# Writing out 100 expert tiles on every engine where a loop of four tiles stood

## The chip, the cores and the metric

The kernel runs on one core of a Trainium2 chip. The core has five engines that run side by side and meet only at semaphores: TensorE (PE in the profile, PEld for its weight loads), VectorE (DVE), ScalarE (ACT), GpSimd (POOL) and SyncE (SP), which here issues DMA transfers. Each engine has a sequencer that goes through the engine's own instruction list in order, waits on semaphores, works on registers, takes branches, and hands the rest to the engine. The metric is device time in microseconds (us) of one execution; less is better.

## The reference

The input x has 8 sequences of 1024 tokens with 256 features, all float32. Each token is normalised, and two branches work on the result:

```
xn = layernorm(x)
s  = attention(xn)           # 16 heads of 16, rotary, bias by distance, causal, softmax
g  = silu(moe(xn))           # 8 experts, the 2 best of each token
     # per expert: (silu(h @ gate.T) * (h @ up.T)) @ down.T, weighted and summed
out = x + s * g
```

## The kernel before

The program has a phase that normalises and routes the tokens, a phase for experts and attention, and a short last phase that multiplies the branches.

Routing puts each token's row into a queue of its expert in DRAM (`queue_x`, in the code `xs`), each queue padded to whole tiles of 128 rows. That makes NX = 136 tiles. A table in SBUF, `tile_table` (in the code `tab`), holds for each tile the row where it starts and the number of its expert; both are known only when the kernel runs, so the engines read them into registers (`value_load`, TENSOR_LOAD in the profile).

The change lies in the expert stage. Tile t goes this way, and five engines work on several tiles at once:

- SP, `load_tile`: waits until TensorE has transposed tile t-4 (the buffer `ffn_x` has four places), reads the start row into a register, issues the DMA `ffn_x<-queue_x` (L817). `store_tile`: waits until VectorE has copied an output, issues `tiles_y<-ffn_y` (L821). SP's `tile` loads tile t, then stores tile t-5.
- TensorE, `tile`: `transpose_x` of tile t+1 (L986, after a wait for that tile's load), then `gate_up` of tile t with that expert's weights (L994, after `expert` has read the expert's number, L1018), `transpose_h` of tile t-1 (L1004), `down` of tile t-2 (L1012).
- ScalarE copies the transposed tiles out of PSUM (L1277, L1290) and takes the tanh (L1283). VectorE multiplies (L1162, L1165) and copies the output (L1173). L1162 runs once a tile, so its starts are a clock of the stage.

Of the 136 tiles, the first TB = 100 are plain. The last TAIL = 36 carry parts of attention's start (a list `fill`) between them and were written out already. Of the 100, tiles 0 to 7 were written out, and tiles 8 to 99 were 23 rounds of a loop over four tiles (`Fori`) on TensorE, VectorE and ScalarE. SP has the same rounds in two loops, one behind the other. In the first, of 16 rounds (tiles 8 to 71, L837), each round ends with `load_tables`: two DMAs that bring one head's bias tables for attention (`att_bias<-bias_rows`, L805, and `att_biasT<-bias_rows`, L808). The second, of 7 rounds (tiles 72 to 99, L841), has tiles alone. Within a loop, addresses and semaphore values that depend on the round are worked out in registers ahead of the instruction that uses them.

```python
            with sp.Fori(2, H + 2) as i:
                for j in range(U):
                    tile(i, j)
                load_tables(i - 2)
```

TensorE waits for all the tables at tile TB (L1023). Behind the 136 tiles come 32 units of attention, written out on every engine.

Of the kernel before, what the change touches and what calls it, by code (L numbers as in the profile page):

```python
# [29 lines left out]
H, HD = 16, 16  # L30
# [436 lines left out]
def phase_c(nc, x, cst, att, ffn, early, frow_dram, xT_dram, ctx_dram, slots_dram, dl_dram, unused, xs, ys, tab, gate_dram):  # L467
# [4 lines left out]
    with ExitStack() as ctx:  # L472
# [6 lines left out]
        U = 4  # L479
# [175 lines left out]
        def plan(u):  # L655
# [9 lines left out]
            for n in range(len(OWN) + 1):  # L665
# [8 lines left out]
                if n == GATE_AT:  # L674
# [5 lines left out]
        TB = NX - TAIL  # L680
        fill = [(at, -3, ("ring", it)) for at, it in zip((0, 0, 1, 1), PROJ)]
# [9 lines left out]
                   (19, -1, ("stack", 0)), (21, -1, ("stack", 1)), (23, -1, ("stack", 2)), (35, -1, ("m",))]  # L691
        plans = {u: plan(u) for u in range(NU)}
        plans.update({u: [st for _, w, st in fill if w == u] for u in range(START, 0)})
        ring_seq = [(u, st[1]) for u in range(START, NU) for st in plans[u] if st[0] == "ring"]
        first_no = {u: next((n for n, (w, _) in enumerate(ring_seq) if w == u), len(ring_seq))
                    for u in range(START, NU)}
        assert [(u, st[1]) for _, u, st in fill if st[0] == "ring"] == ring_seq[:first_no[0]]

        def ring_no(u, r):
# [19 lines left out]
        def fixed(t):  # L719
            return isinstance(t, int)  # L720

        def tiles(eng, body, step, todo):

            for t in range(2 * U):
                body(t // U, t % U)
            with eng.Fori(2, TB // U) as i:
                for j in range(U):
                    body(i, j)
            r = {u: 0 for u in range(START, 0)}
            for k in range(TAIL):  # L730
                body((TB + k) // U, k % U)
                for at, u, st in todo:
                    if at != k:
                        continue
                    if st[0] == "ring":
                        st = (*st, r[u])
                        r[u] += 1
                    step(u, 0, u % NG, st)
# [8 lines left out]
        def _(sp):  # L747
# [55 lines left out]
            def load_tables(h):  # L803

                sp.dma_start(bias[:, bass.ds(h, 1), :].rearrange("p o r -> p (o r)"),  # L805
                             skewed[bass.ds(2 * h, 1), :, 0:WB].rearrange("o p r -> (o p) r")
                             ).then_inc(att["loaded"], 16)
                sp.dma_start(biasT[:, bass.ds(h + 1, 1), :].rearrange("p o r -> p (o r)"),  # L808
                             skewed[bass.ds(2 * h + 1, 1), :, 0:2 * P].rearrange("o p r -> (o p) r")
                             ).then_inc(att["loaded"], 16)  # L810

            def load_tile(i, j):
                t = i * U + j
                if not fixed(t) or t >= U:
                    sp.wait_ge(fxT_psum, t - U + 1)
                row = nc.sync.value_load(tab[0:1, 0, bass.ds(t, 1)], min_val=0, max_val=NROW - P)
                sp.dma_start(fx[:, j, :], xs[bass.ds(row, P), :]).then_inc(fx_loaded[j], 16)  # L817

            def store_tile(t, j):
                sp.wait_ge(fy_ready, t + 1)  # L820
                sp.dma_start(ys[bass.ds(t * P, P), :], fy[:, j % U, :]).then_inc(fy_stored[j % U], 16)  # L821

            def tile(i, j):
                load_tile(i, j)
                store_tile(i * U + j - 5, j - 5)
# [8 lines left out]
            load_tile(1, 0)  # L834
            for j in range(1, U):
                tile(1, j)
            with sp.Fori(2, H + 2) as i:  # L837
                for j in range(U):
                    tile(i, j)
                load_tables(i - 2)  # L840
            with sp.Fori(H + 2, TB // U) as i:  # L841
                for j in range(U):
                    tile(i, j)
            for k in range(TAIL):
                tile((TB + k) // U, k % U)
                for at, u, st in fill_sp:
# [21 lines left out]
        def _(pe):  # L868
# [111 lines left out]
            def transpose_x(i, jj):  # L980
                t, j = i * U + jj, jj % U
                pe.wait_ge(fx_loaded[j], (i + jj // U) * 16 + 16)
                if not fixed(t) or t >= 1:
                    pe.wait_ge(fxT_ready, t)
                for k in range(KD):
                    ins = M.transpose(xt_ps[:, k * P:(k + 1) * P], fx[:, j, k * P:(k + 1) * P], ident[:])  # L986
                ins.then_inc(fxT_psum, 1)
# [19 lines left out]
            def down(t, j, e):  # L1007
                pe.wait_ge(fhT_ready, t + 1)
                if not fixed(t) or t >= 1:
                    pe.wait_ge(fy_ready, t)  # L1010
                for k in range(KD):
                    ins = M.matmul(y_ps, fhT[:, j % 2, k, :],  # L1012
                                   wd[:, bass.ds(e, 1), k, :].rearrange("p o n -> p (o n)"),
                                   start=(k == 0), stop=(k == KD - 1))
                ins.then_inc(fy_psum, 1)

            def expert(t):
                return nc.tensor.value_load(tab[0:1, 1, bass.ds(t, 1)], min_val=0, max_val=E - 1)  # L1018
# [16 lines left out]

            pe.wait_ge(ffn["loaded"], 16 * 2 * E)
            transpose_x(0, 0)
            tiles(pe, tile, step, fill)
            down(NX - 2, (NX - 2) % U, expert(NX - 2))
            transpose_h(NX - 1, (NX - 1) % U)  # L1040
            down(NX - 1, (NX - 1) % U, expert(NX - 1))
# [5 lines left out]
        def _(v):  # L1047
# [120 lines left out]
            def copy_y(i, jj):  # L1168
                t, j = i * U + jj, jj % U
                v.wait_ge(fy_psum, t + 1)  # L1170
                if not fixed(t) or t >= U:
                    v.wait_ge(fy_stored[j], (i + jj // U) * 16)
                V.tensor_copy(fy[:, j, :], y_ps).then_inc(fy_ready, 1)  # L1173
# [18 lines left out]
            def body(u, i, j):  # L1192
                for st in steps(u):
                    step(u, i, j, st)

            tiles(v, tile, step, fill)
            copy_y(NX // U, -2)
            copy_y(NX // U, -1)
            run(body)
# [3 lines left out]
        def _(act):  # L1203
# [69 lines left out]
            def copy_x(t, j):  # L1273
                act.wait_ge(fxT_psum, t + 1)
                if not fixed(t) or t >= 2:
                    act.wait_ge(fgu_psum, t - 1)
                nc.scalar.copy(fxT[:, j % 2].rearrange("p k s -> p (k s)"), xt_ps).then_inc(fxT_ready, 1)  # L1277
# [8 lines left out]
            def copy_h(t, j):  # L1286
                act.wait_ge(fhT_psum, t + 1)
                if not fixed(t) or t >= 2:
                    act.wait_ge(fy_psum, t - 1)
                nc.scalar.copy(fhT[:, j % 2].rearrange("p k s -> p (k s)"), ht_ps).then_inc(fhT_ready, 1)  # L1290
# [14 lines left out]
                    step(u, i, j, st)  # L1305

            copy_x(0, 0)
            tiles(act, tile, step, fill)
            copy_h(NX - 1, (NX - 1) % U)
            run(body)  # L1310
            copy_o(NU - 1)
# [386 lines left out]
```

## Time and profile before

| | us |
|---|---|
| median of 3 runs | 2064.91 (2062.67 to 2068.27) |
| the profiled execution | 2056.92 |
| its span, first to last instruction | 2055.1 |
| expert tiles, from the first to the last load | 222.3 to 677.7 |
| of these, SP's first loop (VectorE's clock at tiles 8 to 72) | 256.83 to 464.39 |
| SP's second loop (tiles 72 to 100) | 464.39 to 548.92 |

The profiled execution is 7.99 us below the median of the timed runs. The profile lists engine instructions with start, duration and the idle time ahead of each, and what ended it. Times in it count from the first instruction. "SPq" is a DMA issue by SP's sequencer.

### The profile page before, as it was taken

How to read it: one execution, taken by the hardware profiler on the slowest of the kernel's cores; microseconds unless marked ns; L12 is line 12 of the kernel's file. 1: busy time of each engine (PE TensorE's matmuls, PEld its weight loads, DVE VectorE, ACT ScalarE, POOL GpSimd, SP SyncE). 2: the span in 40 equal slices, each digit the busy share in tenths (PEclk: the TensorE clock that was granted, in tenths of full speed). 3: DMA queues.
4: the chain of work that ended last, by engine and by line, in shares of the span. 5: the costliest groups of instructions: out<-in, count | busy, mean ns of one | idle time of the engine just before them, and what ended most of it. 6: DMA issues, size and time to landing. Idle time of an engine off the chain costs nothing. (4 is left out here: it accounts for less than half of the span.)

```text
span 2055.1 us, 35763 instructions
## 1 busy us (share of the span) xinstructions
PE 1737.8 (85%) x10133; PEld 922.9 (45%) x10134; DVE 1493.1 (73%) x4709; ACT 1056.9 (51%) x2307; POOL 894.1 (44%) x886
## 2 busy tenths in 40 slices
PE   4451599999999998998998899899899889989777
PEld 3341355556665444444444344344344434443265
DVE  6565133333356799899899999989988998999555
ACT  1110233333342466766766776766676666666622
POOL 3776400000121265566566556555656655563200
PEclk7555799999999999999999999999999999999889
DMA  5775333332244333443453363454344344433379
GB/s 192 257 278 196 118 102 100 100 102 87 77 98 96 73 76 74 72 84 66 70 94 58 68 103 53 73 94 63 68 91 71 58 88 75 61 68 58 114 256 322
DMA packets 191715, 218.60 MB, mean 106 GB/s; under 512 B 60567, under 2 KB 154010, under 8 KB 189516
## 3 DMA queue, kind: packets, MB, share of 16 engines
q1 hardware_dynamic: 178892, 182.68, 39.9%
q0 software_dynamic: 12672, 34.10, 5.1%
q8 instruction: 72, 1.18, 0.3%
q14 instruction: 79, 0.65, 0.1%
HBM read 95.70 MB, written 76.69 MB: 84 GB/s over the span
## 5 line engine op out<-in xcount | busy, mean ns | idle before, releaser
L1236 ACT ACTIVATE late_prob<-c_ps 128x512 f32<-128x512 f32 (+2 forms) x1248 | 646.9, 567 | 230.6 <-DVE c_ps L1136 206.7
L1136 DVE TENSOR_TENSOR c_ps<-c_ps,att_bias 128x240 f32<-128x240 f32 (+2 forms) x896 | 380.5, 438 | 108.6 <-PE c_ps L933 97.1
L1106 DVE CUSTOM_DVE_ANT_1 c_ps<-c_ps,att_biasT 128x512 f32<-128x512 f32 x600 | 408.4, 707 | 10.3 <-PE c_ps L912 7.7
L946 PE MATMUL c_ps<-late_prob,c_vst 128*32 128x512 f32 (+3 forms) x3072 | 329.8, 501 | 45.6 <-ACT late_prob L1236 43.8
L994 PE MATMUL c_ps<-ffn_wgu,ffn_xT 128*128 x544 | 261.8, 604 | 11.0 <-ACT ffn_xT L1277 10.6
L1338 POOL TENSOR_TENSOR c_ra<-c_qkf,att_cos 128x512 f32<-128x512 f32 x64 | 81.6, 1275 | 410.7 <-ACT c_qkf L1210 410.5
L1162 DVE SCALAR_TENSOR_TENSOR ffn_th<-ffn_th,c_ps 128x256 f32<-128x256 f32 x136 | 57.3, 421 | 269.2 <-ACT ffn_th L1283 269.2
L933 PE MATMUL c_ps<-early_qst,early_kst 99*128 99x512 bf16 (+3 forms) x768 | 217.0, 333 | 17.9 <-ACT late_prob L1236 12.4
L1111 DVE TENSOR_REDUCE c_mp<-c_ps 128x1 f32<-128x384 f32 (+3 forms) x352 | 217.1, 632 | 0.0
L912 PE MATMUL c_ps<-early_kst,early_qst 96*128 96x512 bf16 (+3 forms) x768 | 199.5, 329 | 8.1 <-DVE c_mp L1106 7.3
L894 PE MATMUL c_ps<-att_wqkv,att_xT 128*128 128x192 f32 x1024 | 187.0, 325 | 0.0
L894 PEld LDWEIGHTS c_ps<-att_wqkv,att_xT 128*128 128x128 f32 x1024 | 173.2, 189 | 13.2
L1106 DVE CUSTOM_DVE_ANT_0 c_ps<-c_ps,att_biasT 128x256 f32<-128x256 f32 (+2 forms) x424 | 163.9, 430 | 3.4 <-PE c_ps L912 2.4
L1352 POOL TENSOR_TENSOR c_rest<-c_rest,c_part 128x512 f32<-128x512 f32 x64 | 74.1, 1158 | 206.7 <-ACT c_rest L1219 206.7
L238 POOL DMA_INDIRECT queue_x<-a_xn,a_slot x128 | 125.2, 978 | 80.6 <-issue 41.4
L1283 ACT ACTIVATE ffn_th<-c_ps 128x256 f32<-128x256 f32 x136 | 52.2, 384 | 199.1 <-PE c_ps L994 199.0
L933 PEld LDWEIGHTS c_ps<-early_qst,early_kst 99*128 99x128 bf16 x768 | 66.7, 97 | 195.7 <-ACT late_prob L1236 106.7
L1372 POOL DMA_INDIRECT late_y<-tiles_y,c_row_now x128 | 123.5, 965 | 59.0 <-issue 33.0
L1106 DVE DVE_READ_ACCUMULATOR2_ANT c_mp<- 128x1 f32 x1024 | 143.3, 140 | 0.0
L1012 PE MATMUL c_ps<-ffn_wd,ffn_hT 128*128 x544 | 140.1, 380 | 1.4 <-DVE ffn_y L1173 0.8
L994 PEld LDWEIGHTS c_ps<-ffn_wgu,ffn_xT 128*128 128x128 f32 x544 | 93.9, 193 | 82.5 <-issue 82.4
L946 PEld LDWEIGHTS c_ps<-late_prob,c_vst 128*32 128x32 f32 x3072 | 60.7, 108 | 152.1 <-ACT late_prob L1236 90.5
(151 smaller groups left out, 2667.4 us busy)
## 6 DMA issues: line engine op xcount, KB each, us to landing
ffn_x<-queue_x SPq DMA_DIRECT2D x136, 128.0 KB, 2.1
tiles_y<-ffn_y SPq DMA_DIRECT2D x136, 128.0 KB, 1.7
early_qst<-c_part SPq DMA_DIRECT2D x96, 128.0 KB, 4.4
early_kst<-c_part SPq DMA_DIRECT2D x96, 128.0 KB, 5.6
a_xb<-in_x SPq DMA_DIRECT2D x8, 1024.0 KB, 6.3
xT<-a_xT SPq DMA_DIRECT2D x8, 1024.0 KB, 11.9
att_xT<-xT SPq DMA_DIRECT2D x8, 1024.0 KB, 5.7
gate<-late_z SPq DMA_DIRECT2D x32, 256.0 KB, 2.4
```

The lines of the kernel that those rows point to most:

```text
L238: nc.gpsimd.indirect_dma_start(xs[:, :], bass.IndirectOffsetOnAxis(ap=slot[:, j, c * T + t:c * T + t + 1], axis=0), xn[:, j, t, :], None). ...
L894: ins = M.matmul(bank[:, t * 256:t * 256 + 3 * G * HD], xT[:, k, (2 * p + t) * P:(2 * p + t + 1) * P], wqkv[:, k, j, :], start=(k == 0), s ...
L912: ins = M.matmul(bank[:, c:c + keys], qst[j % NG][0:KROWS, h, qt * P:(qt + 1) * P], kst[j % NG][0:KROWS, h, k0:k0 + keys], start=True, sto ...
L933: ins = M.matmul(st_ps[q % NS][:, at:at + e - c], kst[j][0:KROWS + MROWS, h, kt * P:(kt + 1) * P], qst[j][0:KROWS + MROWS, h, kt * P + c:k ...
L946: ins = M.matmul(o_ps[32 * h:32 * h + 32, c0:c1], vst[:, g, kt, h, :], prob[:, (kt * G + h) % PS, c0 - kt * P:c1 - kt * P], start=(kt == 0 ...
L994: ins = M.matmul(gu_ps[:, j % 2, :], fxT[:, j % 2, k, :], wgu[:, bass.ds(e, 1), k, :].rearrange("p o n -> p (o n)"), start=(k == 0), stop= ...
L1012: ins = M.matmul(y_ps, fhT[:, j % 2, k, :], wd[:, bass.ds(e, 1), k, :].rearrange("p o n -> p (o n)"), start=(k == 0), stop=(k == KD - 1))
L1106: ins = V.tensor_tensor_reduce(out=scores, in0=scores, in1=table, scale=1.0, scalar=LOWEST, op0=ALU.add, op1=ALU.max, accum_out=out[:, h, ...
L1111: ins = V.tensor_reduce(out[:, :, 1], bank, AX.X, ALU.max)
L1136: V.tensor_tensor(near, near, bias[:, j * G + h:j * G + h + per, 0:w], ALU.add).then_inc(biased, 1)
L1236: nc.scalar.activation(prob[:, at:at + per, c:e], st_ps[q % NS][:, 0:per * (e - c)].rearrange("p (h k) -> p h k", h=per), ACT.Exp).then_in ...
L1372: nc.gpsimd.indirect_dma_start(y[:, c, t, :], None, ys[:, :], bass.IndirectOffsetOnAxis(ap=row_now[:, c, t:t + 1], axis=0)).then_inc(y_loa ...
```

## The change

The loops of the 100 plain tiles are gone. `tiles` calls each engine's body for t = 0 to 99 with plain numbers, and SP calls `tile(i, j)` for the same rounds, with `load_tables` behind each of the first 16, as before. The work of the engines, its order and the semaphores are the same. Each row, register sum and semaphore value that depended on the round is a constant now; the start row and the expert of a tile still come from the table.

```diff
-        def tiles(eng, body, step, todo):
+        def tiles(body, step, todo):
 
-            for t in range(2 * U):
+            for t in range(TB):
                 body(t // U, t % U)
-            with eng.Fori(2, TB // U) as i:
-                for j in range(U):
-                    body(i, j)
...
-            with sp.Fori(2, H + 2) as i:
+            for i in range(2, TB // U):
                 for j in range(U):
                     tile(i, j)
-                load_tables(i - 2)
-            with sp.Fori(H + 2, TB // U) as i:
-                for j in range(U):
-                    tile(i, j)
+                if i < H + 2:
+                    load_tables(i - 2)
...
-            tiles(pe, tile, step, fill)
+            tiles(tile, step, fill)
```

The calls of `tiles` on VectorE and ScalarE change like TensorE's.

The first place is SP at the end of a round of its first loop. Before, after the last output store of a round (ISA is a register instruction):

```order
L821 ISA
L821 DMA tiles_y<-ffn_y 128x256
L805 ISA x2
L805 DMA att_bias<-bias_rows 128x240
L808 ISA x2
L808 DMA att_biasT<-bias_rows 128x256
L837 REGISTER_ALU
L837 COMPARE_AND_BRANCH
```

From there SP goes back to the head of the loop, where the next round's first tile is loaded:

```order
L837 ISA
L816 ISA
L816 TENSOR_LOAD tile_table
L816 ISA x2
L817 ISA
L817 DMA ffn_x<-queue_x 128x256
```

Now, at the same place on SP (L818 is the store, L802 and L805 the tables, L813 and L814 the load):

```order
L818 DMA tiles_y<-ffn_y 128x256
L802 DMA att_bias<-bias_rows 128x240
L805 DMA att_biasT<-bias_rows 128x256
L813 TENSOR_LOAD tile_table
L813 ISA x2
L814 ISA
L814 DMA ffn_x<-queue_x 128x256
```

The two table DMAs still stand between the store and the next load. Of the twelve other instructions between store and load, eight are gone (four for the tables' addresses, the loop's count, branch and head, one ahead of the load's wait), and the four that fetch the row from the table stay. The one ahead of the store's own wait is gone too.

The second place is TensorE in the last tile of a round, where the next round's first tile is transposed. Before:

```order
L982 ISA
L984 REGISTER_ALU
L986 MATMUL c_ps<-att_ident,ffn_x 128x128 x2
L1018 ISA
L1018 TENSOR_LOAD tile_table
L1018 ISA x2
L994 ISA
L994 MATMUL c_ps<-ffn_wgu,ffn_xT 128x512
```

Now, the same step in any of the 100 tiles (L981 is the transpose, L1013 the expert's number, L989 the gate and up product):

```order
L981 MATMUL c_ps<-att_ident,ffn_x 128x128 x2
L1013 TENSOR_LOAD tile_table
L1013 ISA x2
L989 ISA
L989 MATMUL c_ps<-ffn_wgu,ffn_xT 128x512
```

Three register instructions are gone; the read of the expert's number still stands between the transposes and the product.

## Rows read from the trace of the kernel before

**Rows 1.** Windows by SP's loops: start:end, length, busy us (instructions), clock, DMA share, GB/s.

```profile
256.80:464.30 207.50, 198.60 (x769) 118.56 (x768) 75.19 (x192) 65.20 (x193) 0.00 (x0) 1.00 0.34 101
464.30:548.90 84.60, 84.60 (x337) 52.19 (x337) 32.89 (x84) 28.63 (x86) 0.00 (x0) 1.00 0.28 87
```

**Rows 2.** Timeline of VectorE: start, duration, instruction, idle time before and its releaser.

```profile
244.66 0.42 DVE L1162 SCALAR_TENSOR_TENSOR ffn_th<-ffn_th,c_ps 128x256 f32<-128x256 f32 x1 [1.81 <-ACT ffn_th L1283]
...
253.73 0.42 DVE L1162 SCALAR_TENSOR_TENSOR ffn_th<-ffn_th,c_ps 128x256 f32<-128x256 f32 x1 [1.81 <-ACT ffn_th L1283]
...
256.83 0.42 DVE L1162 SCALAR_TENSOR_TENSOR ffn_th<-ffn_th,c_ps 128x256 f32<-128x256 f32 x1 [1.89 <-ACT ffn_th L1283]
...
311.66 0.42 DVE L1162 SCALAR_TENSOR_TENSOR ffn_th<-ffn_th,c_ps 128x256 f32<-128x256 f32 x1 [1.73 <-ACT ffn_th L1283]
...
314.68 0.42 DVE L1162 SCALAR_TENSOR_TENSOR ffn_th<-ffn_th,c_ps 128x256 f32<-128x256 f32 x1 [1.81 <-ACT ffn_th L1283]
...
318.55 0.42 DVE L1162 SCALAR_TENSOR_TENSOR ffn_th<-ffn_th,c_ps 128x256 f32<-128x256 f32 x1 [2.66 <-ACT ffn_th L1283]
...
464.39 0.42 DVE L1162 SCALAR_TENSOR_TENSOR ffn_th<-ffn_th,c_ps 128x256 f32<-128x256 f32 x1 [1.89 <-ACT ffn_th L1283]
...
548.92 0.42 DVE L1162 SCALAR_TENSOR_TENSOR ffn_th<-ffn_th,c_ps 128x256 f32<-128x256 f32 x1 [1.81 <-ACT ffn_th L1283]
```

**Rows 3.** Waits between 256.8 and 464.3: total us, times, longest.

```profile
PE c_ps L994 <- ACT ffn_xT L1277: 8.8, 16, 0.6
```

**Rows 4.** Timeline of TensorE's weight loads around two stalls, tiles 3 and 27.

```profile
238.36 0.20 PEld L986 LDWEIGHTS c_ps<-att_ident,ffn_x 128*128 128x128 f32 x2 [2.76 <-DMA ffn_x<-queue_x]
239.20 0.30 PEld L994 LDWEIGHTS c_ps<-ffn_wgu,ffn_xT 128*128 128x128 f32 x2 [0.65 <-issue]
...
315.11 0.20 PEld L986 LDWEIGHTS c_ps<-att_ident,ffn_x 128*128 128x128 f32 x2 [0.20 <-issue]
316.11 0.30 PEld L994 LDWEIGHTS c_ps<-ffn_wgu,ffn_xT 128*128 128x128 f32 x2 [0.80 <-issue]
```

**Rows 5.** Timeline of SP's DMA issues: first loop, second loop, written-out tiles.

```profile
310.10 0.35 SPq L821 DMA_DIRECT2D tiles_y<-ffn_y  x1
310.76 0.34 SPq L805 DMA_DIRECT2D att_bias<-bias_rows  x1
311.43 0.34 SPq L808 DMA_DIRECT2D att_biasT<-bias_rows  x1
312.95 0.35 SPq L817 DMA_DIRECT2D ffn_x<-queue_x  x1
...
489.95 0.35 SPq L821 DMA_DIRECT2D tiles_y<-ffn_y  x1
491.64 0.35 SPq L817 DMA_DIRECT2D ffn_x<-queue_x  x1
...
544.11 0.35 SPq L821 DMA_DIRECT2D tiles_y<-ffn_y  x1
545.22 0.34 SPq L817 DMA_DIRECT2D ffn_x<-queue_x  x1
...
578.75 0.34 SPq L821 DMA_DIRECT2D tiles_y<-ffn_y  x1
579.14 2.01 SPq L760 DMA_DIRECT2D early_qst<-c_part  x3
```

**Rows 6.** From L817's and L808's sources, 256 to 464: us from issue to landing.

```profile
DMA to landing us min/median/max: 1.9/2.0/2.2
...
DMA to landing us min/median/max: 2.2/2.3/2.4
```

**Rows 7.** VectorE's output copies just ahead of two of SP's stores.

```profile
309.51 0.41 DVE L1173 COPY ffn_y<-c_ps 128x256 f32<-128x256 f32 x1
...
543.67 0.41 DVE L1173 COPY ffn_y<-c_ps 128x256 f32<-128x256 f32 x1
```

**Rows 8.** Windows and instruction DMA of attention, 700 to 2030 (columns as in Rows 1).

```profile
700.00:2030.00 1330.00, 1186.58 (x7826) 560.14 (x7825) 1159.11 (x3592) 875.42 (x1800) 710.87 (x700) 0.98 0.46 88
...
q8 instruction: 61, 1.00, 0.4%
```

More of the change, by code:

```diff
@@ L1194, in body @@
                     step(u, i, j, st)
-            tiles(v, tile, step, fill)
+            tiles(tile, step, fill)
             copy_y(NX // U, -2)
@@ L1307, in _ @@
             copy_x(0, 0)
-            tiles(act, tile, step, fill)
+            tiles(tile, step, fill)
             copy_h(NX - 1, (NX - 1) % U)
```

## The prediction

> **What bounds the kernel now.** I read the windows first, cut at the ends of SP's two loops. In both, TensorE runs at the full granted clock (1.00, its 2.4 GHz level), and POOL does nothing. In the second stretch TensorE is busy 84.60 of 84.60 us: nothing there can be won except by less TensorE work. In the first it is busy 198.60 of 207.50 us [rows 1]. The reader is to see that the two stretches do the same tile work and differ by idle time on TensorE alone.
>
> Next I used VectorE's L1162, which runs once a tile, as a clock. The 64 tiles of the first stretch take 464.39 - 256.83 = 207.56 us, or 3.24 each. The 28 of the second take 548.92 - 464.39 = 84.53 us, or 3.02 each. The written-out tiles 4 to 7 also step by 3.02: three steps in 253.73 - 244.66 = 9.07 us [rows 2]. So a loop round as such costs nothing: the seven rounds of the second stretch have the same branches on TensorE, VectorE and ScalarE and keep the pace of written-out code. What is lost is lost in the 16 rounds with bias tables. Within one of these, the step from 311.66 to 314.68 is 3.02 and the next, to 318.55, is 3.87 [rows 2]. There is one long step in each round: the table of waits lists L994 held up 16 times [rows 3].
>
> That table names ScalarE's copy as releaser, and the name misleads. L994 of tile 27 needs the copy of x tile 27, made a step earlier; the copy named is that of tile 28. The weight loads tell what happens: the two L986 loads (the transposes of x tile 28) come at 315.11 after a wait, and L994 follows only at 316.11, 1.00 us later, with no data outstanding [rows 4]. Between the two stands the read of the expert's number into a register. TensorE's sequencer goes in order: while it waits for the x tile it can't read ahead, and the read, else hidden behind the earlier products, lies bare.
>
> Why is that x tile late? SP's issues show it. Tile 28's load goes out at 312.95 and takes 2.0 us to land [rows 5, 6], so it is there at about 314.95, just ahead of 315.11. It went out 2.85 us after the store ahead of it (310.10). In the second loop the same place takes 491.64 - 489.95 = 1.69 us and in written-out code 545.22 - 544.11 = 1.11 us [rows 5]. The two table DMAs with their address sums and the loop's branch push it back, and landing itself is no slower than elsewhere (1.9 to 2.2 us over all 64 loads) [rows 6]. So the bound of the first stretch is TensorE with one SP delay a round on top.
>
> **The change part by part.**
>
> *What the late loads cost now.* At 3.02 us a tile, 64 tiles take 193.28 us. The loss is 207.56 - 193.28 = 14.28 us, or 0.89 a round.
>
> *How much earlier the load goes out.* The part that stays on SP, the table read and the load, takes 1.11 us in written-out code. Each table DMA now has a fixed address. What such an issue takes is bounded by two rows: 0.39 us from a store to the next written-out DMA (578.75 to 579.14), and 0.67 for one of three in a row (2.01 / 3), which is also what a table takes now with its address sums (310.76 to 311.43) [rows 5]. I take 0.39: those three carry attention's stacks, and the tables' own issue lasts 0.34 like the store's. Then store to load takes 1.11 + 2 x 0.39 = 1.89 us in place of 2.85, or 0.96 less; at 0.67 it is 2.45, or 0.40 less. The store goes out earlier as well: the output copy ends at 309.92 and the store follows 0.18 later, but in written-out code 0.03 later (544.08 to 544.11) [rows 5, 7]. That adds 0.15. The load leaves 1.11 us earlier, at the least 0.55.
>
> *How much earlier it has to be.* L994 must come 0.89 us earlier. From the transposes' weight load to L994 takes 1.00 us in the loop, but 0.84 in the written-out tile 3, whose x tile was late too (238.36 to 239.20) [rows 4]. If that holds, 0.89 - 0.16 = 0.73 is enough; if not, 0.89. The 1.11 covers both, so all 16 stalls go: -14.3 us. The next thing late is nothing but TensorE's own work, at 3.02 us a tile.
>
> *What if the load leaves less early.* With 0.55 against 0.73, 0.18 us a round stays, 2.9 us in all. If x lands like the second table, 2.3 us in place of 2.0 [rows 6], since it now follows closer behind the tables, the remainder is 0.48 and 7.7 us stay. If the step to L994 also keeps its 1.00, it is 0.64, and 10.2 us stay. So the gain lies between 4.1 and 14.3.
>
> *Branches and register sums of the other engines, and SP's second loop.* Costed at nothing: 3.02 us a tile with them and without [rows 2]. What hides them is TensorE's queue of products, during which the sequencers run ahead. Bare, SP's branch with its sums would cost 1.69 - 1.11 = 0.58 us a round, 4.1 us over the seven rounds; nothing of that is there to be won.
>
> *More code.* 88 tiles' instructions are added to each of four engines. TensorE runs 1537 / 64 = 24 products and weight loads a tile [rows 1], with some 12 register and wait instructions, 36 in all. In attention, written out before too, (7826 + 7825) / 61 = 257 of its instructions go on one packet of the instruction queue q8 [rows 8]; so the 88 tiles bring 88 x 36 / 257 = 12 more packets, one in about 21.6 us. In attention one comes in 1330 / 61 = 21.8 us [rows 8]. The price of one lies between nothing, if it is fetched ahead, and about 3.4 us, if TensorE stands still for a DMA's 2.0 us and the packet's own time (0.4% of 16 engines over 1330 us, shared by 61, is 1.4 us) [rows 6, 8]. I take nothing, as the pace is that of attention, where TensorE is still busy 1186.58 of 1330 us [rows 8], with 61 such packets. The Trainium skill's page "Runtime: NRT & Kernel Launch", section "Instruction fetch mechanics", says that a sequencer fetches the next block of code while it executes the current one and that crossing a block's border is mostly hidden. By it this part is also about nothing; by the upper row bound it would be 41 us, so the whole sign hangs on it. A packet may also share a DMA engine with an x load; with slack of 0.38 us (1.11 - 0.73) a few such loads could be late by some tenths: under 1 us in all.
>
> *Downstream.* Tile 100 starts 14.3 us earlier. TensorE's wait for the tables there (L1023) is over long before: the last goes out in round 16 of 23. Everything behind follows tile 100 in each engine's order, so the end moves by the same.
>
> Sum: 2056.92 - 14.3 = 2042.6 for an execution like the profiled one. That one ran 7.99 us below the median of the timed runs, so for the median I forecast 2064.91 - 14.3 = 2050.6 us, 0.7% less. About 0.3% (6.2 us) is what a measurement of this kernel can tell from no change.
>
> **The rivals.**
>
> *Part of the stall stays* (0.55 us earlier or less): 2.9 to 10.2 us remain, 2053.5 to 2060.8. For it: the table DMAs still stand ahead of the load in the same order. Against it: a DMA with a fixed address went out 0.39 us after a store. Chance 0.13, a third of it within 0.3%.
>
> *Nothing changes.* The load might be held by the tables' transfers in the DMA queues and not by SP's instructions; then it lands when it did, and the time is 2064.9. Against it: the late loads land 2.0 us after issue like all others, 2.2 at most [rows 6]. Chance 0.04.
>
> *Slower, by code fetches.* TensorE stalls at each new block. From 14.3 / 12 = 1.2 us a block on, the gain is gone. At 2.0 us, a DMA's landing, 12 blocks cost 24 us, and the time is 2064.9 - 14.3 + 24 = 2074.6. For it: the loop needed no new code for 280 us, and in this stage TensorE has no idle time to hide a fetch. Against it: attention's pace of packets. Chance 0.06.
>
> *A gain in every round.* The stall could be TensorE's own branch and not the x tile; then all 23 rounds would have it, and 23 x 0.89 = 20.5 us would come back: 2044.4. Against it: seven of the rounds run at 3.02 us a tile with that same branch [rows 2]. Chance 0.02. The same section of the Trainium skill says that a taken branch whose target is outside the code held stalls for a fetch, which is a reason to unroll; the seven rounds show no such stall here.
>
> **How the numbers follow.** The forecast's own case, all 16 stalls gone and nothing new, has 0.75 and gives 2050.6. The range is made from it and the partial case. Its low end is 2042.6, this gain on an execution as quick as the profiled one. Its high end is 2060, the partial case's far end. That leaves out the cases of no change and slower code, and the spread of runs, below 2 in 10. Faster by over 0.3%: 0.75 + 0.02 + two thirds of 0.13 = 0.86. Within: 0.04 + a third of 0.13, and a little of the fetch case: 0.09. Slower: 0.05.
>
> **What would show it.** Right: L994 has no wait on ScalarE's copy in tiles 8 to 99; L1162 steps by 3.02 throughout, about 278 us from tile 8 to tile 100 (292.1 before); store to load over the tables near 1.9 us, the x tile on hand before its transposes are due. Wrong: a longer step every fourth tile (the stall stayed), or every seventh (code); q8 packets about 12 more in number with TensorE idle around them; store to load near 2.45. The prediction fails if a fixed-address table DMA costs SP as much as one with sums, or if the added code isn't fetched ahead.

## The result, and the profile after

The changed kernel takes 2051.18 us (median of 5 runs, 2048.85 to 2056.85), against 2064.91 (2062.67 to 2068.27) before. The ratio is 0.9937, with a 95% interval from 0.9916 to 0.9958: faster by 0.6%. The forecast was 2050.6.

| | before | after |
|---|---|---|
| median of the runs, us | 2064.91 | 2051.18 |
| profiled execution, us | 2056.92 | 2051.18 |
| its span, us | 2055.1 | 2049.0 |
| tile 8 to tile 100, us | 292.09 | 278.40 |

The windows come first, cut at the same tiles as before; the columns are those of [rows 1].

```profile
260.60:454.40 193.80, 193.65 (x770) 119.49 (x769) 75.55 (x192) 65.30 (x194) 0.00 (x0) 1.00 0.37 109
454.40:539.00 84.60, 84.60 (x338) 52.25 (x337) 33.06 (x84) 28.53 (x86) 0.00 (x0) 1.00 0.29 88
```

TensorE is now busy 193.65 of 193.80 us where it was busy 198.60 of 207.50. The second stretch has not moved. Nearly all of the idle time that told the two stretches apart is gone. Idle time fell by 8.75 us and the stretch by 13.7: records of products that run back to back overlap (four of L1012, 0.38 us each, cover 1.03 us before), and beside a stall they don't, so part of each stall had been counted as busy.

VectorE's clock instruction (L1162 before, L1157 now) at tile 8, at tiles 61 to 63, at tile 72 and at tile 100:

```profile
260.66 0.42 DVE L1157 SCALAR_TENSOR_TENSOR ffn_th<-ffn_th,c_ps 128x256 f32<-128x256 f32 x1 [1.81 <-ACT ffn_th L1278]
...
420.81 0.42 DVE L1157 SCALAR_TENSOR_TENSOR ffn_th<-ffn_th,c_ps 128x256 f32<-128x256 f32 x1 [1.81 <-ACT ffn_th L1278]
423.83 0.42 DVE L1157 SCALAR_TENSOR_TENSOR ffn_th<-ffn_th,c_ps 128x256 f32<-128x256 f32 x1 [1.81 <-ACT ffn_th L1278]
427.26 0.42 DVE L1157 SCALAR_TENSOR_TENSOR ffn_th<-ffn_th,c_ps 128x256 f32<-128x256 f32 x1 [2.22 <-ACT ffn_th L1278]
...
454.45 0.42 DVE L1157 SCALAR_TENSOR_TENSOR ffn_th<-ffn_th,c_ps 128x256 f32<-128x256 f32 x1 [1.81 <-ACT ffn_th L1278]
...
539.06 0.42 DVE L1157 SCALAR_TENSOR_TENSOR ffn_th<-ffn_th,c_ps 128x256 f32<-128x256 f32 x1 [1.81 <-ACT ffn_th L1278]
```

These are the answers to [rows 2]. The 64 tiles of the first stretch take 454.45 - 260.66 = 193.79 us (207.56 before), the 28 of the second 84.61 (84.53). Among the 92 steps only one is longer than 3.2 us: 423.83 to 427.26, which is 3.43. Before there were 16.

SP's issues around the tables, first as in [rows 5], then in the round of that one long step:

```profile
310.24 0.33 SPq L818 DMA_DIRECT2D tiles_y<-ffn_y  x1
310.61 0.43 SPq L802 DMA_DIRECT2D att_bias<-bias_rows  x1
311.09 0.46 SPq L805 DMA_DIRECT2D att_biasT<-bias_rows  x1
312.31 0.35 SPq L814 DMA_DIRECT2D ffn_x<-queue_x  x1
...
419.02 0.33 SPq L818 DMA_DIRECT2D tiles_y<-ffn_y  x1
419.39 0.43 SPq L802 DMA_DIRECT2D att_bias<-bias_rows  x1
419.87 0.46 SPq L805 DMA_DIRECT2D att_biasT<-bias_rows  x1
421.09 0.35 SPq L814 DMA_DIRECT2D ffn_x<-queue_x  x1
```

Store to load is 312.31 - 310.24 = 2.07 us in both rounds, where it was 2.85. A table costs SP 0.48 us (310.61 to 311.09), where it cost 0.67. So SP was no later in the round of the long step than in the others.

TensorE's weight loads where it needs the tiles that these two loads bring ([rows 4] before; L981 transposes that tile, L989 is the gate and up product of the tile ahead of it), and then the sequencer's read of the expert's number (L1013; duration in ns, start in us):

```profile
315.30 0.36 PEld L981 LDWEIGHTS c_ps<-att_ident,ffn_x 128*128 128x128 f32 x2
315.63 0.30 PEld L989 LDWEIGHTS c_ps<-ffn_wgu,ffn_xT 128*128 128x128 f32 x2
...
424.08 0.36 PEld L981 LDWEIGHTS c_ps<-att_ident,ffn_x 128*128 128x128 f32 x2
424.82 0.30 PEld L989 LDWEIGHTS c_ps<-ffn_wgu,ffn_xT 128*128 128x128 f32 x2 [0.38 <-issue]
```

```profile
L1013 PEldq TENSOR_LOAD <-tile_table x1: 300/300/300, 314.4 to 314.4; - x1
...
L1013 PEldq TENSOR_LOAD <-tile_table x1: 298/298/298, 424.0 to 424.0; - x1
```

In the usual round the product's load follows 0.33 us behind the transposes': the expert number had been read while earlier products were queued. The sequencer still waits there for the x tile: its read starts 0.04 us after the tile's landing, but 0.89 us ahead of the transposes. In the other round the tile landed only 0.15 us ahead of the transposes, and the read lies bare: 0.74 us. The transposes themselves were on time. Why did the tile land late, with SP on time? The DMA views of tiles 8 to 100 tell: the landings of L814's 92 loads (min, median, max), and the packets that carry instructions.

```profile
DMA to landing us min/median/max: 1.9/2.0/3.1
```

```profile
q8 instruction: 13, 0.21, 0.3%
q14 instruction: 13, 0.11, 0.1%
```

In [rows 6] no load took over 2.2 us, and before, the same stretch had no packet of q8 and 2 of q14. The load issued at 421.09 landed 2.85 us later. A q8 packet that took 0.93 us started at 421.34, in the midst of it. This is a fetch of the added code, met by a load that had little time to spare. Seven of the loads up to tile 100 took 2.56 to 3.12 us, each with a q8 packet in its time. The other six cost nothing; the longest, of tile 57, went out 1.08 us behind a store, with no table between. In all twelve traces, every x load of tiles 10 to 100 that took over 2.4 us has a q8 packet in its time.

TensorE's waits over tiles 8 to 100 ([rows 3] has those of the first stretch before):

```profile
PEld c_ps L999 <- issue: 48.4, 184, 0.3
PEld c_ps L989 <- issue: 44.3, 185, 0.4
```

No entry holds L989 up on ScalarE's copy any more. What is left overlaps running products.

The stage lost 13.69 us, but the profiled executions lie only 5.74 apart. The rest lies outside these 92 steps. In this execution tile 8 came 3.83 us later (the first x load went out at 224.57, 222.29 before; over all executions here, of either kernel, it is 221.4 to 225.9). The tiles behind tile 100 gave 2.4 us more (138.4 us to tile 135 before, 136.0 now), and 2.1 of it lies in the step of tile 119. There the execution of before shows TensorE idle for a late x tile and then at its 1.2 GHz level, the granted clock at 0.50 for 3.41 us:

```profile
625.91 0.44 PE L986 MATMUL c_ps<-att_ident,ffn_x 128*128 128x128 f32 x2 [1.65 <-DMA ffn_x<-queue_x]
```

```profile
626.90:630.31 3.41, 3.35 (x4) 1.40 (x5) 0.00 (x0) 0.00 (x0) 1.06 (x1) 0.50 1.05 119
```

Two other kernels of this case show that fall, the fourth below and the one with four extra reads; the nine others idle there for 1.2 to 1.6 us and show none. The fourth has the stage's whole gain and the fall, the second has little of the gain and no fall, so nothing ties these 2.4 us to the change. Attention, from its first exponential to its last, took 1261.2 us against 1255.0. Its window, as in [rows 8]:

```profile
700.00:2030.00 1330.00, 1187.24 (x7780) 562.71 (x7773) 1154.00 (x3572) 867.21 (x1785) 706.73 (x697) 0.97 0.46 89
```

The granted clock is 0.97 on average, 0.98 before: more of this attention ran at the 1.2 GHz level (70 us between those two exponentials, 50 us before). In twelve profiled executions attention's length went from 1255.0 us, with 50 us at the lower level, to 1268.2, with 77, and no kernel changes attention. The profiled execution of before had the shortest attention of all, some 6 us below the middle of the twelve. That accounts for most of the 8 us by which it lay below its median, and the medians, 13.73 us apart, show the stage's gain where the two profiles don't.

### The profile page after: what moved, and what is told of

It reads as the page before. It is cut to its first block and busy times, and to the rows that moved or that the text cites. A ratio compares the mean times of both kernels' runs of the same rounds, so it can differ in the third digit from the quotient of the medians.

```text
span 2049.0 us, 34694 instructions
## 1 busy us (share of the span) xinstructions
PE 1743.4 (85%) x10133; PEld 931.6 (45%) x10133; DVE 1495.8 (73%) x4709; ACT 1056.7 (52%) x2307; POOL 893.3 (44%) x886
## 5 line engine op out<-in xcount | busy, mean ns | idle before, releaser
L989 PE MATMUL c_ps<-ffn_wgu,ffn_xT 128*128 x544 | 259.2, 600 | 2.4 <-ACT ffn_xT L1272 1.8
L1157 DVE SCALAR_TENSOR_TENSOR ffn_th<-ffn_th,c_ps 128x256 f32<-128x256 f32 x136 | 57.3, 421 | 253.4 <-ACT ffn_th L1278 253.4
L1272 ACT COPY ffn_xT<-c_ps 128x256 f32<-128x256 f32 x136 | 50.8, 374 | 144.6 <-PE c_ps L981 144.6
```

What stands on the lines that cost most here:

```text
L989: ins = M.matmul(gu_ps[:, j % 2, :], fxT[:, j % 2, k, :], wgu[:, bass.ds(e, 1), k, :].rearrange("p o n -> p (o n)"), start=(k == 0), stop= ...
```

## The experiments

The theory: in each of SP's first 16 rounds the x tile behind the tables lands too late, because SP issues its load late; TensorE then waits at the transposes, and the read of the expert's number behind them, which cannot start before the wait ends, adds to the stall. The rivals: the branches of TensorE, VectorE and ScalarE cost the time; or the tables' transfers do, in the queues; or the loops as such.

**Half of the change each.** The first kernel writes out SP's loops alone and leaves the three engines theirs. The second does the reverse.

```diff
-            with sp.Fori(2, H + 2) as i:
-                for j in range(U):
-                    tile(i, j)
-                load_tables(i - 2)
-            with sp.Fori(H + 2, TB // U) as i:
+            for i in range(2, TB // U):
                 for j in range(U):
                     tile(i, j)
+                if i < H + 2:
+                    load_tables(i - 2)
```

> SP's two loops are written out; TensorE, VectorE and ScalarE keep their loops of four tiles. Theory (SP sends the load of a round's first tile too late): all 16 stalls go, tiles 8 to 100 take 278 to 279 us in place of 292.1, and the run is 13 to 14 us faster than the kernel before. Rival (the branch and register work of TensorE's own loop makes the stall): the 16 long steps stay, tiles 8 to 100 take 289 us or more, under 3 us gained.

Measured: 2049.77 us beside 2063.08 for the kernel before, ratio 0.9947 (0.9924 to 0.9971). VectorE's clock instruction at tile 8 and at tile 100:

```profile
258.14 0.42 DVE L1160 SCALAR_TENSOR_TENSOR ffn_th<-ffn_th,c_ps 128x256 f32<-128x256 f32 x1 [1.89 <-ACT ffn_th L1281]
...
536.54 0.42 DVE L1160 SCALAR_TENSOR_TENSOR ffn_th<-ffn_th,c_ps 128x256 f32<-128x256 f32 x1 [1.81 <-ACT ffn_th L1281]
```

That is 278.40 us, the same as with the whole change, with one long step (3.50). SP's part brings all of it. The long step has no q8 packet beside it: that round's load went out 2.40 us behind the store, in place of 2.07, and landed after 2.26.

```diff
-        def tiles(eng, body, step, todo):
+        def tiles(body, step, todo):
 
-            for t in range(2 * U):
+            for t in range(TB):
                 body(t // U, t % U)
-            with eng.Fori(2, TB // U) as i:
-                for j in range(U):
-                    body(i, j)
```

> TensorE, VectorE and ScalarE are written out as in the changed kernel, SP keeps its two loops. Theory: the 16 long steps stay; each is some 0.16 us shorter, since TensorE's step from the transposes to the next product is shorter in written-out code (0.84 in place of 1.00 us), so tiles 8 to 100 take about 289.5 us and 2 to 3 us are gained. Rival (TensorE's loop makes the stall): about 278 us and 13 to 14 us gained.

Measured: 2060.06 us beside 2063.08, ratio 0.9981 (0.9963 to 0.9998); tile 8 to tile 100 in 288.14 us, with the long step in all 16 rounds. SP's store and load, and TensorE's weight loads behind a late tile:

```profile
309.06 0.35 SPq L818 DMA_DIRECT2D tiles_y<-ffn_y  x1
...
311.91 0.35 SPq L814 DMA_DIRECT2D ffn_x<-queue_x  x1
```

```profile
314.02 0.31 PEld L983 LDWEIGHTS c_ps<-att_ident,ffn_x 128*128 128x128 f32 x2
314.86 0.30 PEld L991 LDWEIGHTS c_ps<-ffn_wgu,ffn_xT 128*128 128x128 f32 x2 [0.53 <-issue]
```

Store to load is 2.85 us, as in [rows 5]: with SP's loop kept, SP is as late as before. The step from the transposes to the product is 0.84 us, the figure of the written-out tile 3 in [rows 4], in place of 1.00. So these engines' branches cost a little, but only inside the stall. What remains of a stall is (203.53 - 193.28) / 16 = 0.64 us, where 203.53 is the time from tile 8 to tile 72.

**The stall met at its two ends, with all loops kept.** The third kernel reads the expert's number ahead of the wait for x. SP stays as late as it was.

```diff
+                e = expert(t)
                 if not fixed(t) or t < NX - 1:
                     transpose_x(i, j + 1)
-                gate_up(t, j, expert(t))
+                gate_up(t, j, e)
```

> The kernel before with all its loops; on TensorE alone, the read of tile t's expert number is moved ahead of the transposes of tile t+1 and so ahead of their wait for the x tile. Theory (the late x tile costs so much because this read stands behind the wait): the x tile is as late as before, but the long step shrinks from 0.89 us over to about 0.2, and tiles 8 to 100 take about 281.5 us, 10 to 11 us gained. Rival (the lateness of the tile itself is the whole cost): the long steps stay at about 0.9 us over, tiles 8 to 100 at 292.

Measured: 2047.5 us, ratio 0.9909 (0.9878 to 0.994); 279.30 us, and only two steps over 3.2 (3.23 and 3.37).

```profile
311.53 0.35 SPq L821 DMA_DIRECT2D tiles_y<-ffn_y  x1
...
314.37 0.35 SPq L817 DMA_DIRECT2D ffn_x<-queue_x  x1
```

```profile
316.58 0.20 PEld L986 LDWEIGHTS c_ps<-att_ident,ffn_x 128*128 128x128 f32 x2 [0.24 <-issue]
316.81 0.30 PEld L994 LDWEIGHTS c_ps<-ffn_wgu,ffn_xT 128*128 128x128 f32 x2
```

SP's load still goes out 2.84 us behind the store, and the transposes still start after a gap of 0.24 us. But the product now follows them by 0.23 us, not 1.00, and the stall is all but gone. So the bare register read was most of it, and the late load only what bared it. The expected 281.5 us was too high: less than 0.1 us a round stays, not 0.2.

The fourth kernel gives each table its own tile of the round.

```diff
                 for j in range(U):
                     tile(i, j)
-                load_tables(i - 2)
+                    if j < 2:
+                        load_tables(i - 2, (j,))
```

> The kernel before with all its loops; in SP's first loop the two table DMAs of a round no longer stand together at its end ahead of the branch, but behind the round's first and second tile. Theory: each load is pushed back by one thing at a time (0.67 us for a table, 0.58 for the branch), which the slack of the x tiles covers as it covers the branch in SP's second loop; all 16 stalls go with no code written out, tiles 8 to 100 take 278 to 279 us, 13 to 14 us gained. Rival (the loops themselves cost it, or the tables' transfers do): the 16 long steps stay, perhaps at another tile of the round, 288 us or more.

Measured: 2046.72 us, ratio 0.9912 (0.9878 to 0.9946); 278.51 us, one long step (3.53, at tile 9, where a q8 packet met the load of tile 10). SP's issues, the store and load at a round's end and then the first table:

```profile
310.43 0.35 SPq L824 DMA_DIRECT2D tiles_y<-ffn_y  x1
312.11 0.35 SPq L820 DMA_DIRECT2D ffn_x<-queue_x  x1
313.38 0.35 SPq L824 DMA_DIRECT2D tiles_y<-ffn_y  x1
314.06 0.34 SPq L806 DMA_DIRECT2D att_bias<-bias_rows  x1
315.33 0.34 SPq L820 DMA_DIRECT2D ffn_x<-queue_x  x1
```

No load has both tables ahead of it: 1.68 and 1.95 us from store to load. The loops and the branches are all still there, in this kernel and the third, and the loss is not, so two rivals fall. The third, the tables' transfers, falls with the first kernel: there the pair still stands straight ahead of the load, only issued in less time, and the stall is gone.

**The delay put back.** Is 2.07 us from store to load safe? The changed kernel got two, then four, extra reads of a register on SP behind each pair of tables.

```diff
                 if i < H + 2:
                     load_tables(i - 2)
+                    for n in range(2):
+                        nc.sync.value_load(tab[0:1, 0, bass.ds(n, 1)], min_val=0, max_val=NROW - P)
```

> The changed kernel; on SP, behind each of the 16 pairs of table DMAs, two further reads of the tile table into a register (their values unused), some 0.45 us each by their share of a load in written-out code. Theory: the load's lead over the point where TensorE stalls is about 0.4 us (the one late load of the changed kernel landed 0.8 us later than usual and cost 0.41); so 0.9 us more puts a long step of about 0.5 us back into each of 16 rounds, and tiles 8 to 100 take about 286.5 us. Rival (what counts is that the tile has landed before its transposes, and it lands 0.9 us ahead of them): no long step, 278.4 us.

Measured: one run, 2065.01 us, beside 2064.24 for the kernel before; tile 8 to tile 100 in 290.75 us, with all 16 stalls back.

```profile
340.55 0.33 SPq L818 DMA_DIRECT2D tiles_y<-ffn_y  x1
...
341.39 0.45 SPq L805 DMA_DIRECT2D att_biasT<-bias_rows  x1
343.70 0.34 SPq L814 DMA_DIRECT2D ffn_x<-queue_x  x1
```

Table to load is 2.31 us against 1.22 in the changed kernel, 1.09 us more, or 0.54 for each read. The stall averages (290.75 - 278.40) / 16 = 0.77, so some 0.3 us of lateness cost nothing. The expected 286.5 was too low: a read had been put at 0.45 us.

> As the run with two reads, with four. Theory: 1.8 us of delay less 0.4 of lead leaves about 1.4 us a round, 22 us in all, and tiles 8 to 100 take about 301 us, 15 more than with two reads: past the lead, each microsecond on SP costs a microsecond a round. Rival (the stall is the bare register read alone, of fixed length): about 0.9 us a round as in the kernel before, 292 us.

Measured: one run, 2081.58 us; 316.01 us, expected 301. Most rounds' long step is 4.8 us, 1.8 over the pace: 4 x 0.54 less 0.4. The miss beyond the reads' price is in five rounds of 5.2 to 7.5 us. In one of them SP's rows are these:

```profile
346.45 0.34 SPq L814 DMA_DIRECT2D ffn_x<-queue_x  x1
346.83 1.79 SPq L818 DMA_DIRECT2D tiles_y<-ffn_y  x1
```

A q8 packet of 1.26 us started at 346.99: this load landed 3.05 us after its issue, and the store behind it kept SP for 1.79 us in place of 0.33. That is 1.0 us of the 2.7 by which this step, 7.49 us, exceeds the usual one. The granted clock accounts for the rest. TensorE's windows, while it waits for that tile and after (columns of [rows 1]):

```profile
346.00:349.50 3.50, 1.66 (x8) 0.91 (x6) 1.18 (x3) 0.65 (x2) 0.00 (x0) 1.00 0.27 76
350.43:353.84 3.41, 3.41 (x4) 1.34 (x5) 0.00 (x0) 0.00 (x0) 0.00 (x0) 0.50 0.35 114
```

At half the clock, 3.41 us of work cost an estimated 1.7 us more. The steps of 6.95 and 7.03 us have the same fall; those of 5.20 and 5.88 us run at 1.00, and there a table's issue beside a q8 packet took SP 0.89 and 1.42 us in place of 0.43. So a fetch costs when a tile has no spare time left, as in the changed kernel's one long step, and the idle time that follows can cost the clock on top.

**Without written-out code.** The edits of the third and the fourth kernel can both be made to the kernel before, with every loop kept.

> The kernel before with all its loops and both edits that removed the stalls without writing anything out: the tables spread over a round's first and second tile, and the expert's number read ahead of the transposes. Theory: at 3.02 us a tile there is nothing left to win, so it stands with the changed kernel: no long step, tiles 8 to 100 in about 278 us, 13 to 14 us faster than the kernel before (2049 to 2051 against 2063 to 2065). Rival (writing out gives something beyond the stalls): it is behind the changed kernel by some us, tiles 8 to 100 in 280 or more.

Measured: 2044.3 us beside 2064.24, ratio 0.9893 (0.987 to 0.9916); 277.91 us from tile 8 to tile 100, with no long step at all:

```profile
258.97 0.42 DVE L1167 SCALAR_TENSOR_TENSOR ffn_th<-ffn_th,c_ps 128x256 f32<-128x256 f32 x1 [1.89 <-ACT ffn_th L1288]
...
536.88 0.42 DVE L1167 SCALAR_TENSOR_TENSOR ffn_th<-ffn_th,c_ps 128x256 f32<-128x256 f32 x1 [1.81 <-ACT ffn_th L1288]
```

This is faster than the changed kernel by some 7 us, of which this stage has 0.5. To see whether that holds, three kernels ran beside each other: the changed one again, this one again, and the changed one with both edits.

> The changed kernel once more, beside the loops with both edits on the same chip. Theory (stalls are all there is): 2049 to 2051, as before, tiles 8 to 100 in 278.4 us, and within 3 us of the loops with both edits. Rival (writing out costs some 5 us elsewhere, as the first runs of the kernels that keep loops suggest): 5 us or more behind them again.

> The loops with both edits once more. Theory: within 3 us of the changed kernel on the same chip, tiles 8 to 100 in 277.9 us. Rival: 5 us or more ahead of it again.

> The changed kernel with both edits. Theory: no long step at all, tiles 8 to 100 in 278.0 us, and the same as the other two within 3 us. Rival (written-out code costs something elsewhere): like the changed kernel, 5 us or more behind the loops with both edits.

| | median, us | ratio (95%) | tile 8 to 100, us | long steps |
|---|---|---|---|---|
| before | 2062.08 | | | |
| changed | 2050.51 | 0.9944 (0.9926 to 0.9962) | 279.99 | 2 (3.97, 3.99) |
| loops, both edits | 2044.22 | 0.9907 (0.9889 to 0.9925) | 277.91 | none |
| changed, both edits | 2046.54 | 0.9923 (0.99 to 0.9946) | 277.99 | none |

That the changed kernel would come within 3 us is missed: the loops with both edits stay ahead of it, by 6.3 us, which is the rival's figure. Of this 0.5 to 2.1 us is shown in this stage: behind the tables the changed kernel's loads have so little time to spare that one or two of them an execution meet a code packet and stall (in the second profile those of tiles 16 and 36, landing after 3.37 and 3.40 us), while with both edits the same 13 packets cost nothing. Another 1.2 to 1.4 us is in tiles 100 to 135, which the moved read touches too: 136.0 us in both profiles of the changed kernel, 134.6 and 134.8 in those of the loops. The remaining 3 to 4.5 us are not traced to a cause: attention, which no edit touches, took 1259.0 and 1259.5 us in the loops' two profiles, 1261.2 and 1263.5 in the changed kernel's, all within the spread of the twelve. Written out with both edits the kernel is 2.3 us behind the loops, where the two intervals overlap, and 4.0 ahead of the changed one, where 3 at most had been expected. Whether written-out code costs something outside the 100 tiles stays open.

## Why the prediction came out as it did

**What bounded the first stretch: right.** It was SP's late load, one stall a round. Spreading the tables or writing out SP alone removes it; writing out the other engines alone leaves it. That the stretches differ by idle time alone was not quite so: 8.9 of the 14.3 us were idle, the rest was counted as busy.

**The read that lies bare: right, and a larger part than the text made of it.** The forecast used it to explain where the 1.00 us goes and let the earlier load cure it. Moving that one read gives 12.79 of the 13.69 us with SP still late.

**How much earlier the load goes out: too large.** A fixed-address table was taken at 0.39 us, the issue behind a store; it takes 0.48. Store to load is thus 2.07 us and not 1.89, and the load leaves 0.94 us earlier counted from the output copy (312.31 against a copy that ends at 310.22; 3.03 apart before), not 1.11. The bound of 0.55 was not reached.

**How much earlier it has to be: too large as well.** 0.73 us was predicted; with the three engines written out and SP late, 0.64 stays to be won. So the two errors of 0.1 to 0.2 us cancel, which is luck, and the spare time comes out near the predicted 0.38: the load of the one long step landed 0.85 us later than usual and cost 0.41, which makes 0.44, and the runs with extra reads give 0.3 to 0.4.

**14.28 us: 13.69 measured.** 0.41 of the difference is the collision, which the forecast had as "under 1 us in all". In the changed kernel's second profile two collisions cost 1.9 us, so that bound was too tight by a factor of two.

**More code costing nothing: right in its size, not in every tile.** Twelve more q8 packets were worked out, and there are 13. TensorE never stood still for one: at 0.15 us idle in both stretches together, none of the 13 can have cost a DMA's 2 us. The Trainium skill, page "Runtime: NRT & Kernel Launch", section "Instruction fetch mechanics", says that crossing a block's border is mostly hidden. The trace agrees for the engine that fetches. Where a fetch was felt here was a data transfer in flight with the packet (2.85 us to land and not 2.0).

**Branches: right.** With every loop kept and both edits made, the stage takes 277.91 us, 3.02 a tile. The same section of the Trainium skill names the stall at a taken branch whose target is outside the code held as a reason to unroll; in this kernel's loops no such stall shows.

**Downstream: right for the medians** (13.73 us apart, 13.69 in the stage), **and not to be seen in two single profiles** (5.74 apart). The forecast placed its low end by carrying the gain over to the profiled execution of before; with attention's spread of 13 us, a single execution could not have tested it.

The rivals: part of the stall staying, nothing changing and a gain in all 23 rounds are excluded by the steps. Slower by code fetches had the right agent and the wrong victim: not TensorE's sequencer but an x load, at 0.4 to 2 us and not 24.

## What to carry to other kernels

When an engine waits at one instruction, look at what its sequencer must still do behind that wait: with the register read done ahead, while work is queued, the step from the transposes to the product took 0.23 to 0.33 us, and with the read bare 0.74 to 1.00; moving the read ahead of the wait can be worth as much as curing the late transfer. When a loop loses time, compare rounds that differ in one thing before blaming the loop: here 23 rounds had the branch and 16 had the stall. Spare time at the tightest transfer is worth more than the pace alone shows, since it is what absorbs a chance collision.

## What the runs showed of the hardware

A packet of instructions (16 KB on q8) took 0.93 and 1.26 us in the two rounds shown, and the x loads that met them landed after 2.85 and 3.05 us in place of 2.0. A store issued in such a moment kept SP for 1.79 us in place of 0.33. A register read on SP, with the register work around it, took 0.54 us. A stall in which TensorE was busy 1.66 of 3.50 us was followed by 3.41 us at a granted clock of 0.50. And attention's length ranged over 13 us between executions, which is as much as this change is worth; the shortest had 50 us at the 1.2 GHz level and the longest 77.
